# One barrier between stages, a reordered opening of the wide attention, and ALiBi reads spread over the periods

## The diff under test

- `end_stage` no longer clears and has no barrier of its own; the next stage's GpSimd program clears the retired semaphores first. A block's own ending stays.
- The wide stage's first pair has three value tiles ahead of its first turn, and a changed order after it; an exponential on a scratch column stands at the head of ScalarE's program; two norm tiles take other PSUM banks, so the first scores wait for all low tiles of x; in the last pair two value steps move behind a turn and an output.
- ALiBi reads one group of heads a period in place of two in every other period, and multiplies them accordingly; its bias load is issued ahead of two weight loads.

```diff
     def end_stage(self):
-        self.nc.clear_and_free_semaphores(self.sems)
-        self.nc.all_engine_barrier()
-        self.sems, self.kept = self.kept, []
+        self.retired, self.sems, self.kept = self.sems, self.kept, []
+
+    def clear_retired(self):
+
+        self.nc.clear_and_free_semaphores(self.retired)
+        self.retired = []
...
-              "ffn_d": (2, 3, 2, 3, 0, 1, 0, 1), "wide": (2, 3, 4, 5, 3, 4, 3, 4), "ffn_f": (0, 1, 2, 3, 0, 1, 0, 1)}
+              "ffn_d": (2, 3, 2, 3, 0, 1, 0, 1), "wide": (2, 3, 4, 5, 3, 4, 5, 2), "ffn_f": (0, 1, 2, 3, 0, 1, 0, 1)}
...
             @block.gpsimd
             def _(pool):
+                if core.retired:
+                    core.clear_retired()
...
-FIRST = [("turn", 0), ("scores", 1)] + [s for s in PAIR[2:] if s[0] != "last_out"]
+FIRST = ([("v", 0), ("v", 1), ("v", 2), ("turn", 0), ("scores", 1), ("v", 3), *quarters("exp", 1), ("lo", 0), ("q", 1, 0),
+          *quarters("norm", 1, 0, 1), ("k", 1, 0), *quarters("norm", 1, 2, 3)] + PAIR[PAIR.index(("values", 0)):])
...
-LAST = ([s for s in PAIR if s not in NEXT] + [("begin_xn", 0), ...
+def last_order(steps):
+
+    for step, behind in ((("values", 1), ("turn", 2)), (("values", 3), ("out", 2))):
+        steps.remove(step)
+        steps.insert(steps.index(behind) + 1, step)
+    return steps
+
+
+LAST = (last_order([s for s in PAIR if s not in NEXT]) + [("begin_xn", 0), ...
...
+        exp_table = sb("exp_table", [P, 1])
...
+                act.activation(exp_table[:], core.power[:, 0:1], ACT.Exp)
                 for w in "qk":
                     act.sem_inc(s_whi[w], 1)
...
                             if fixed(i, -1):
                                 pe.wait_ge(norm.s_rest, len(norm.rest))
+                                pe.wait_ge(norm.s_lo, NT)
...
-READ_AT = {7: (0, 1), 9: (2, 3), 11: (4,), 12: (5,), 14: (6,)}
-INVERTED_AT = {8: (0, 1), 10: (2, 3), 12: (4,), 13: (5,)}
-MULTIPLIED_AT = {(9, 2): 0, (9, 4): 1, (11, 2): 2, (11, 4): 3, (13, 2): 4, (14, 2): 5}
-HIGH_AT = {(10, 0): 0, (10, 2): 1, (11, 4): 2, (12, 0): 3, (13, 4): 4, (14, 4): 5, (15, 4): 6}
-LOW_AT = {(10, 1): 0, (10, 3): 1, (11, 5): 2, (12, 1): 3, (13, 5): 4, (14, 5): 5, (15, 4): 6}
+READ_AT = {6: (0,), 7: (1,), 8: (2,), 9: (3,), 11: (4,), 12: (5,), 14: (6,)}
+INVERTED_AT = {7: (0,), 8: (1,), 9: (2,), 10: (3,), 12: (4,), 13: (5,)}
+MULTIPLIED_AT = {(8, 3): 0, (9, 3): 1, (10, 3): 2, (11, 2): 3, (13, 2): 4, (14, 2): 5}
+HIGH_AT = {(10, 0): 0, (10, 2): 1, (11, 0): 2, (11, 4): 3, (13, 4): 4, (14, 4): 5, (15, 4): 6}
+LOW_AT = {(10, 1): 0, (10, 3): 1, (11, 1): 2, (11, 5): 3, (13, 5): 4, (14, 5): 5, (15, 4): 6}
...
+                sp.dma_start(bias_rows[:, 0, :], b_qkv[0:2 * D].rearrange("(r p) -> r p", p=P)).then_inc(qd.s_bias, 16)
                 stage(2)
                 stage(3)
-                sp.dma_start(bias_rows[:, 0, :], b_qkv[0:2 * D].rearrange("(r p) -> r p", p=P)).then_inc(qd.s_bias, 16)
```

More of the change, by code:

```diff
@@ L67, in __init__ @@
         self.ctx = ctx
-        self.sems, self.kept, self.stages = [], [], []
+        self.sems, self.kept, self.retired, self.stages = [], [], [], []
         self.nat = self.sbuf("nat", [P, 4, D])
@@ L1031 @@
           ("k", 2, 1), *quarters("norm", 4)]
-FIRST = [("turn", 0), ("scores", 1)] + [s for s in PAIR[2:] if s[0] != "last_out"]
+FIRST = ([("v", 0), ("v", 1), ("v", 2), ("turn", 0), ("scores", 1), ("v", 3), *quarters("exp", 1), ("lo", 0), ("q", 1, 0),
+          *quarters("norm", 1, 0, 1), ("k", 1, 0), *quarters("norm", 1, 2, 3)] + PAIR[PAIR.index(("values", 0)):])
 NEXT = [*BEFORE, ("load", "q"), ("load", "k"), ("load", "v")]
-LAST = ([s for s in PAIR if s not in NEXT] + [("begin_xn", 0), ("begin_xn", 1), ("out", 4), ("begin_xn", 2), ("begin_xn", 3), ("out", 5), ("begin_xt", 0), ("begin_xt", 1),
+def last_order(steps):
[3 more added lines that the diff above has]
+    return steps
+LAST = (last_order([s for s in PAIR if s not in NEXT]) + [("begin_xn", 0), ("begin_xn", 1), ("out", 4), ("begin_xn", 2), ("begin_xn", 3), ("out", 5), ("begin_xt", 0), ("begin_xt", 1),
                                                ("out", 6), ("begin_xt", 2), ("begin_xt", 3), ("prepare", 0), ("prepare", 1),
```

## The computation

```python
x = x + 0.5 * lora_experts(layernorm(x))      # 8 experts of rank 16, the top 2, plus a dense base
x = x + alibi_attention(layernorm(x))         # 32 heads of 16, causal, ALiBi slopes, biases
x = x + 0.5 * lora_experts(layernorm(x))
x = x + 0.5 * swiglu(layernorm(x))            # 512 -> 2 x 512 -> 512
x = x + wide_attention(layernorm(x))          # 32 heads of 128, causal
x = x + 0.5 * swiglu(layernorm(x))
```

## The kernel as it stood

| | before |
|---|---|
| time, median of 3 | 1604.82 us (1599.2 to 1609.89) |
| the profiled execution: its time / its span | 1613.92 / 1612.2 us |
| TensorE busy | 1540.7 us (96%) |
| VectorE busy | 937.1 us (58%) |
| ScalarE busy | 647.4 us (40%) |
| GpSimd busy | 305.2 us (19%) |
| TensorE clock granted, mean | 0.976 |

### One profiled run, no edit

The page is one execution under the profiler, slowest core; times in us unless marked ns, Lnnn a source line. Parts: engine busy times, 40 slices in busy tenths (PEclk is TensorE's granted clock), DMA queues, the critical chain, the costliest instruction groups (busy, mean ns, idle before and its releaser), DMA issues. The chain is left out here.

```text
span 1612.2 us, 25001 instructions
## 1 busy us (share of the span) xinstructions
PE 1540.7 (96%) x8874; PEld 1265.5 (78%) x8874; DVE 937.1 (58%) x2450; ACT 647.4 (40%) x1298; POOL 305.2 (19%) x336
## 2 busy tenths in 40 slices
PE   6899997979998999999999999999999999999899
PEld 6675543567877888888988888889888888898777
DVE  6667776376454656656556565565565655655652
ACT  2235664322323544534435445344354453443331
POOL 3113443240220211202102112021021120210030
PEclk9999996889998999999999999999999999999999
DMA  3165664220110101101101011011010110110011
GB/s 112 53 160 163 193 201 136 68 65 27 59 51 16 52 14 39 52 0 52 39 13 52 13 39 52 0 52 39 13 52 13 39 52 0 52 39 1 0 60 53
DMA packets 79351, 88.14 MB, mean 55 GB/s; under 512 B 16360, under 2 KB 49392, under 8 KB 79296
## 3 DMA queue, kind: packets, MB, share of 16 engines
q1 hardware_dynamic: 79296, 87.42, 18.4%
HBM read 68.04 MB, written 19.23 MB: 54 GB/s over the span
## 5 line engine op out<-in xcount | busy, mean ns | idle before, releaser
L57 PE MATMUL psum<-xt_hi,first_weights 128*128 128x512 f32 x640 | 257.0, 402 | 3.9 <-DVEq L1928 1.7
L59 PE MATMUL psum<-xt_hi,first_weights 128*128 128x512 f32 x640 | 251.2, 392 | 0.0
L58 PE MATMUL psum<-xt_lo,first_weights 128*128 128x512 f32 x640 | 250.7, 392 | 0.0
L1112 POOL TENSOR_TENSOR wide_wo_lo<-wide_stage_o,wide_wo_hi 128x1024 fp32r<-128x1024 f32 x16 | 38.6, 2412 | 721.2 <-ACT wide_wo_hi L1108 721.2
L57 PE MATMUL psum<-wide_wv_hi,xt_hi 128*128 128x256 f32 x512 | 146.6, 286 | 2.4 <-DVE wide_v_lo L1247 2.4
L57 PEld LDWEIGHTS psum<-xt_hi,first_weights 128*128 128x128 f32 x640 | 120.9, 189 | 33.6 <-issue 3.6
L939 ACT ACTIVATE wide_probs<-wide_probs,wide_shift 128x128 f32<-128x128 f32 (+3 forms) x256 | 140.8, 552 | 8.2 <-DVE wide_shift L930 8.2
L58 PE MATMUL psum<-wide_wv_lo,xt_hi 128*128 128x256 f32 x512 | 143.3, 280 | 0.0
L59 PE MATMUL psum<-wide_wv_hi,xt_lo 128*128 128x256 f32 x512 | 143.3, 280 | 0.0
L59 PEld LDWEIGHTS psum<-xt_hi,first_weights 128*128 128x128 f32 x640 | 120.8, 189 | 26.5
L980 ACT ACTIVATE wide_pt_hi<-psum 128x1280 fp32r<-128x1280 f32 x64 | 79.5, 1242 | 149.0 <-PE psum L973 149.0
(11 more groups left out here) (318 smaller groups left out, 3466.7 us busy)
## 6 DMA issues: line engine op xcount, KB each, us to landing
nat<-L_attn_wq SPq DMA_DIRECT2D x32, 256.0 KB, 3.0
nat<-L_attn_wkv SPq DMA_DIRECT2D x16, 512.0 KB
wide_stage_v<-L_attn_wkv SPq DMA_DIRECT2D x16, 512.0 KB
wide_stage_o<-L_attn_wo SPq DMA_DIRECT2D x16, 512.0 KB, 3.6
alibi_ka<-alibi_k_rows SPq DMA_DIRECT2D x32, 200.0 KB
alibi_q_rows<-first_weights SPq DMA_DIRECT2D x24, 256.0 KB, 3.0
alibi_k_rows<-first_weights SPq DMA_DIRECT2D x24, 256.0 KB, 3.1
alibi_qa<-alibi_q_rows SPq DMA_DIRECT2D x32, 192.0 KB
```

The costliest lines, as they stand in the source:

```text
L57: pe.matmul(out, w_hi, x_hi, start=first, stop=False)
L58: pe.matmul(out, w_hi, x_lo, start=False, stop=False)
L59: return pe.matmul(out, w_lo, x_hi, start=False, stop=last)
```

## A guess before measuring

TensorE was taken to bound the kernel, busy 1540.7 of 1612.2 us. Boundaries 4, opening 6, shift-row waits 3, clock 5 and bias load 1 sum to 19 us, rounded to 17: predicted 1588 us, range 1573 to 1602.

## Measured

New time over old: 0.9924, so faster.

The changed kernel takes 1590.51 us (median of 20 runs, 1586.72 to 1607.41) against 1605.01 us for the kernel before, measured beside it (20 runs, 1598.49 to 1616.82). The ratio is 0.9924, with a 95% interval from 0.9905 to 0.9943: 12 us faster, between 9 and 15. The medians lie 14.5 us apart; five of the changed kernel's twenty runs, at a mean granted clock of 0.974 or less, took 1601 to 1607 us, and the others 1587 to 1594.

What follows compares the result with a forecast made beforehand.

Steps and rivals of the forecast that it cites:

- two of its terms, 8 us together: ALiBi: thinner reads shorten TensorE's wait for shift rows by some 3 us; avoiding the fall of the clock gives 5 us.
- less idle would also mean less of the lower clock: Opening of the wide stage: with less idle the clock should also fall less; no size of its own.
- the whole opening: Wide stage: value products fill the first wait (4.2 us), the second (2.4 us) mostly goes, clock falls less; 6 us.
- The table load ahead of the stage: Wide stage's opening: the table load leaves the chain to the first probabilities; no size of its own.
- The first scores' wait for all low tiles of x: Wide stage's opening: a new wait that gives back about 1 us.
- Boundaries between stages: Five boundaries: about 0.8 us goes each time on the path, clearing moves to GpSimd's first instructions; 4 us in all.
- ALiBi's bias load: ALiBi: issuing the bias load earlier is worth about 1 us.
- ALiBi's reads: ALiBi: thinner reads shorten the 6.3 us wait for shift rows by some 3 us, plus 5 us of clock.
- the way to a loss: ALiBi: reads share DMA engines with earlier fills, shift rows late twice, clock falls again; 16 us more, 1612 us.
- The half weight: ALiBi: sparing 32 us at half speed would give about 10 us more; at half weight, 5 us.

## Afterwards

### Why the forecast held, and where its sum was wrong

The forecast was 1588 us (1573 to 1602), by 19 us of terms. The measured gain is 12 us, between 9 and 15. The total lay within the range, but two of its terms, 8 us together, were wrong; that others were too small made up for some 4 us of that, which was luck.

**The main cause is the order of the wide attention's first pair.** Three value products stand ahead of the first turn (the transposing of the probabilities) and fill the time in which VectorE and ScalarE make the probabilities. With the old order put back alone the kernel took 1599.01 us in place of 1590.51, and the second turn ended 48.5 us after the stage's start in place of 41.5; at the same clock the runs lie 7.3 us apart, give or take 2.1. The two waits that it removes were 4.2 and 2.4 us in the profile of before, and 2.8 us each with the old order put back. With them went one stretch of some 3 us at a granted clock of 0.50, the 1.2 GHz level, so the forecast that less idle would also mean less of the lower clock held here. The forecast had 6 us for the whole opening; it is 7.3 us with everything in it (old opening put back: 1599.13 us). The table load ahead of the stage shortened the wait that remained under the old order, from 4.2 to 2.8 us, so its 1.28 us do lie on that chain under the old order. The Trainium skill, "ScalarE activation tables: per-element evaluation and per-set limits", section "What a function is on this engine", gives such a load 1283 ns, and the trace agrees with 1.28 us. Behind the value products it seems not to matter any more: the changed kernel's probabilities were ready 1.9 us before the turn (485.5 and 487.4 us), though no run has the load alone put back. The first scores' wait for all low tiles of x, forecast to cost 1 us, does so: it is 3.0 us, in place of 2.1 us that the transposes waited before.

**Boundaries between stages: forecast 4 us, shown 3.7 us.** The forecast took 0.8 us at each of the five for the second barrier, and held that little would wait for the clearing in its new place. TensorE waited 8.6 us at the five boundaries with the clearing and the second barrier put back, and 4.9 us without them; by the runs at the same clock the price is 4.7 us, give or take 2.0. Behind ALiBi only 0.4 us were won (2.1 to 1.7 us), as TensorE waits there for the moved clearing.

**ALiBi's bias load: forecast 1 us, measured 3.4 us.** With the load put back behind two weight loads (one run), ALiBi's first exponential started 58.0 us into the stage, against 54.6 us. The forecast gave no row for this term. In the profile of before TensorE waited 2.3 us for these rows; the products behind start later by all of such a wait (1.9 us with the load put back), and behind it the clock was at its lower level, at 76 us, where the changed kernel's was not.

**ALiBi's reads: forecast 3 us of shorter waits and 5 us of clock, measured none.** This is the step that failed. The forecast held that reading one group of heads a period would shorten TensorE's wait for the shift rows and, at half weight, spare it a long stretch at the lower clock. With the old reads put back the kernel took 1589.03 us, no slower than the changed one (at the same clock -0.4 us, give or take 2.6). The wait for the shift rows did not shrink: 6.3 and 6.4 us in the two traces with the old reads, 5.2 to 10.5 us in the six with the new ones. The longest single wait fell, from 5.1 and 5.2 us to between 3.7 and 4.5, but in four of the six the rows came late three or four times in place of twice. The forecast had named that as the way to a loss, by reads that share the DMA engines with earlier fills; the rows did come late more often, the loss of 16 us did not come, and what makes the rows late was not isolated. The bytes that are read are the same. And the long stretch at 0.50, which the profiled execution of before has from 260 to 292 us, was not a property of the old reads: it is missing with the old reads in the changed kernel (no window of 8 us below 0.62), and it stands in two of six executions with the new reads, at 0.50 for 47.6 and 30.5 us. The forecast took one execution's stretch for the kernel's habit. The half weight that it gave this term kept the error on the clock to 5 us.

**The last pair's new order was left out of the sum.** In the traces the order of the stage's last two value steps costs 1.3 us of the opening's lead; by time it can't be told from none (1592.25 us with the old order).

By the traces: 7.3 + 3.7 + 3.4 - 1.3 = 13.1 us, within the measured 9 to 15. The rest of the 20.3 us between the two profiled executions, some 7 us, is not shown to be the change's: 5.9 us lie in ALiBi between the start of its tenth period and that of its last, where the clock differed and executions of one code differ by up to 9.6 us, and 2 us in the first stage, which the change leaves as it was.

### What to carry to other kernels

Where the first element of a software pipeline waits for a chain of small steps on other engines, pull independent products ahead of it: here an order with three of them in front was worth 7 us, more than the five barriers. A small load that a small transpose needs early belongs in front of the large ones in its queue; here that brought 3.4 us in one trace. Where times scatter with the clock, compare runs at the same clock: 11.6 us between two medians came down to 4.7 us. And a stretch at a lower clock in one profile is one execution: before it is priced, look for it in a second profile of the same code.

### What was not expected of the hardware

The length of the lowered clock differs between executions of the same ALiBi code. In the changed kernel TensorE waited 4.2 us for shift rows until 255.8 us, and the granted clock behind that was 0.50, the 1.2 GHz level, until about 259 us and 1.00 from there to 270 us. In the kernel with the old first order it waited 4.4 us until 240.4 us, and the clock stayed at 0.50 until about 287 us, while TensorE was busy for 43.9 of 47.6 us. The first is this window (us, TensorE busy and instructions, granted clock, DMA share, GB/s):

```profile
255.80:259.00 3.20, 3.20 (x13) 0.50 0.65 207
```

That the rows are to be believed is seen in the matmuls. The same group of eight value products inside the long stretch and, in the changed kernel, at 1.00 (start us, us, instruction):

```profile
262.04 1.48 PE L2134 MATMUL psum<-alibi_probs,alibi_v 128*17 128x384 f32 x8
```

```profile
262.51 0.84 PE L2135 MATMUL psum<-alibi_probs,alibi_v 128*17 128x384 f32 x8
```

And a product of 512 columns followed the next by 0.43 us at 0.50 in the wide opening of before, and by 0.23 us at 1.00. The Trainium skill, "TensorE: Matmul & The Clock Gate", section "Seeing it yourself", warns that the clock has been seen stuck at a quarter for over 50 us and that such records are not to be trusted alone; these traces show up to 47.6 us, at 0.50 and not lower, and the matmuls bear the records out. What ends such a stretch no run here shows.
